# A Winograd-style convolution with mixed weights: taps laid out by output half, steps ordered one by one

### Which function is being tuned?

```python
# x: (16, 256, 56, 56) f32, weight: (K=4, 256, 256, 3, 3), att_w: (4, 256), att_b: (4,)
def layer(x):
    v = gn(x)                     # group norm, 32 groups of 8 channels
    pooled = jnp.mean(v, axis=(2, 3))
    att = sigmoid(pooled @ att_w.T + att_b)
    agg_w = jnp.einsum('nk,kocij->nocij', att, weight)   # one 3x3 kernel per sample
    out = jax.vmap(conv_one)(v, agg_w)                   # 3x3, stride 1, padding 1
    return x + out
```

### What does the change do?

The taps, their transform U and the mix tiles are laid out by output half o instead of input half c, so that tiles 0 to 3 and half of tile 4 make all taps of output half 0. The largest magnitude is found per output half in the first sample, each half with its own scale. A transform of VectorE is split in a beginning (T) and an end (E), and each of these, each small operation of the statistics and each take has a place of its own in the order. The first part of a sample's groups stands in the epoch of the sample before, and the mixes stand between groups. GpSimd runs one all-reduce at the start, and the last input piece of sample 0 is loaded in two DMAs. The amount of transform work, of groups and of mixes is the same.

TensorE:

```diff
             def mix_tile(n, m):
-                if m == 0:
+                if MIXES[0][(n, m)] == n * TAKES + 1:
                     pe.wait_ge(att_ready, n + 1)
...
             def group(n, k, o):
                 if chunk == 0:
-                    pe.wait_ge(u_lo, count(U_LO, n, [(c, j) for c in range(CT)]))
+                    pe.wait_ge(u_lo, reached(U_LO, n, [(o, j)]))
...
             def epoch(n, more):
-                group(n, 0, 0)
...
                 group(n, 7, 0)
-                group(n, 7, 1)
                 group(n, 8, 0)
                 group(n, 8, 1)
-                if more:
+                group(n, 9, 1)
+                if more:
+                    mix_tile(n + 1, 1)
                     mix_tile(n + 1, 0)
-                    mix_tile(n + 1, 1)
                     mix_tile(n + 1, 2)
+                group(n, 9, 0)
+                if more:
+                    mix_tile(n + 1, 5)
                     mix_tile(n + 1, 3)
                     mix_tile(n + 1, 4)
-                    mix_tile(n + 1, 5)
+                group(n, 10, 0)
+                if more:
+                    mix_tile(n + 1, 8)
+                group(n, 11, 1)
+                if more:
                     mix_tile(n + 1, 6)
+                group(n, 11, 0)
+                if more:
                     mix_tile(n + 1, 7)
-                    mix_tile(n + 1, 8)
-                group(n, 9, 0)
-                group(n, 9, 1)
-                group(n, 10, 0)
                 group(n, 10, 1)
-                group(n, 11, 0)
-                group(n, 11, 1)
+                if more:
+                    group(n + 1, 0, 0)
+                    group(n + 1, 1, 0)
+                    group(n + 1, 2, 0)
+                    group(n + 1, 3, 0)
+                    group(n + 1, 0, 1)
...
+                    group(n + 1, 7, 1)
...
             mix_tile(0, 4)
+            mix_tile(0, 6)
             mix_tile(0, 5)
-            mix_tile(0, 6)
+            mix_tile(0, 8)
             mix_tile(0, 7)
-            mix_tile(0, 8)
             keep_clock(72)
             group(0, 0, 0)
+            group(0, 1, 0)
             group(0, 2, 0)
+            group(0, 3, 0)
             group(0, 0, 1)
```

In the first sample the mixes of sample 1 are three runs of three tiles. The prologue of VectorE:

```diff
+            first_weigh()
+            norm_too(0, 0, 0, 1)
+            w_max(1)
+            v_begin(0, 0, 0, 3)
             attention(0)
-            v_pair(0, 0, 0, 3)
-            w_max(4)
-            v_pair(0, 0, 0, 1)
+            v_end(0, 0, 0, 3)
+            v_end(0, 0, 0, 4)
+            d_last(0)
+            v_begin(0, 0, 0, 1)
+            w_max(3)
+            v_end(0, 0, 0, 1)
+            w_bound(0)
+            v_low(0, 0, 3)
             v_low(0, 0, 4)
...
+            w_scale(0)
+            u_begin(0, 0, 1)
             v_low(0, 0, 1)
-            w_bound()
-            u_pair(0, 0, 1)
-            w_scale()
-            unscales()
+            u_end(0, 0, 1)
+            u_end(0, 0, 2)
+            unscales(0)
```

More of the change, by code:

```diff
@@ L62, with places @@
       -PA ** 3 * UNSCALE / F_A, -UNSCALE / F_B, UNSCALE / F_A, PB ** 3 * UNSCALE / F_B)
-E_FIRST = [
[3 rows of a table removed]
-]
-E_LATER = [
[3 rows of a table removed]
-]
-E_ORDER = (E_FIRST, E_LATER)
+def places(first, later, last=None, has=None):
+    order = []
+    for n in range(N):
+        now = last if last and n == N - 1 else later
+        for ahead, *item in (first if n == 0 else now):
+            sample = ahead if n == 0 else n + ahead
+            if sample < N and (has is None or has(sample, *item)):
+                order.append((sample, *item))
+    return {item: i + 1 for i, item in enumerate(order)}, order
@@ new lines @@
+GROUPS_AT_FIRST = [
[5 rows of a table added]
+]
+GROUPS_AT_LATER = [
[3 rows of a table added]
+]
+GROUPS_AT = places(GROUPS_AT_FIRST, GROUPS_AT_LATER)
+MIXES_FIRST = [
+    (0, 0), (0, 1), (0, 2), (0, 3), (0, 4), (0, 6), (0, 5), (0, 8), (0, 7), (1, 2), (1, 1), (1, 0), (1, 5), (1,
+    4), (1, 3), (1, 8), (1, 6), (1, 7)
+]
+MIXES_LATER = [
+    (1, 1), (1, 0), (1, 2), (1, 5), (1, 3), (1, 4), (1, 8), (1, 6), (1, 7)
+]
+MIXES = places(MIXES_FIRST, MIXES_LATER)
+E_MADE_FIRST = [
[6 rows of a table added]
+]
+E_MADE_LATER = [
[3 rows of a table added]
+]
+E_MADE = places(E_MADE_FIRST, E_MADE_LATER)
@@ L93 @@
 ]
 U_LO_LATER = [
-    (0, 1), (0, 2), (1, 1), (1, 3), (1, 2), (0, 3), (1, 4), (1, 0), (0, 0), (0, 4), (1, 5), (0, 5)
-]
-U_LO = (U_LO_FIRST, U_LO_SECOND, U_LO_LATER)
+    (1, 0, 3), (1, 0, 1), (1, 0, 2), (1, 0, 4), (1, 1, 1), (1, 1, 4), (1, 1, 3), (1, 1, 2), (1, 0, 5), (1, 1,
+    0), (1, 1, 5), (1, 0, 0)
+]
+U_LO = places(U_LO_FIRST, U_LO_LATER)
+TAKES_DVE_FIRST = [
+    (0, "other", 2, 0), (0, "other", 3, 0), (0, "other", 2, 1), (0, "other", 3, 1), (0, "edge", 4, 1), (0,
+    "rows", 3, 0), (0, "edge", 5, 0), (0, "edge", 5, 1), (0, "rows", 3, 1), (0, "edge", 4, 0), (0, "other", 9,
+    1), (0, "other", 8, 0), (0, "other", 9, 0), (0, "edge", 10, 0), (0, "other", 8, 1), (0, "rows", 9, 0), (0,
+    "edge", 11, 0), (0, "edge", 11, 1), (0, "edge", 10, 1), (0, "rows", 9, 1), (1, "other", 2, 1), (1, "other",
+    3, 0), (1, "other", 2, 0), (1, "other", 3, 1)
+]
@@ new lines @@
+TAKES_DVE_LATER = [
+    (0, "edge", 5, 0), (0, "edge", 5, 1), (0, "edge", 4, 1), (0, "rows", 3, 1), (0, "rows", 3, 0), (0, "edge",
+    4, 0), (0, "other", 8, 0), (0, "other", 9, 0), (0, "other", 9, 1), (0, "other", 8, 1), (0, "edge", 10, 0),
+    (0, "rows", 9, 0), (0, "edge", 11, 0), (0, "rows", 9, 1), (0, "edge", 11, 1), (0, "edge", 10, 1), (1,
+    "other", 3, 0), (1, "other", 3, 1), (1, "other", 2, 1), (1, "other", 2, 0)
+]
+TAKES_DVE_LAST = [
+    (0, "edge", 5, 0), (0, "edge", 5, 1), (0, "edge", 4, 1), (0, "rows", 3, 1), (0, "rows", 3, 0), (0, "edge",
+    4, 0), (0, "other", 8, 0), (0, "other", 9, 0), (0, "other", 9, 1), (0, "other", 8, 1), (0, "rows", 9, 0),
+    (0, "rows", 9, 1), (0, "edge", 10, 0), (0, "edge", 10, 1), (0, "edge", 11, 0), (0, "edge", 11, 1)
+]
@@ L166, with is_split @@
-NA, ND, NS = len(TAKES_ACT_LATER), len(TAKES_DVE_LATER), len(SUMS_LATER)
+    (1, "x", 0, 1), (1, "sq", 1, 1), (1, "x", 0, 0), (1, "sq", 1, 0), (1, "sq", 0, 1), (1, "x", 1, 0), (1, "sq",
+    0, 0), (1, "x", 1, 1)
+]
+SUMS = places(SUMS_FIRST, SUMS_LATER)
+TILES = (
+    (0,), (0,), (0,), (0,), (0, 1), (1,), (1,), (1,), (1,),
+)
+PART = 512
+TAKES = len(TILES)
+SPLIT = ((8, 7), (6, 5), (4, 3), (2, 1), (0,))
+def is_split(n, at):
+    return n < len(SPLIT) and at < len(SPLIT[n])
+W_HI_FIRST = [
+    (0, 0), (0, 1)
+]
@@ L167 @@
+W_HI_LATER = [
+    (0, 1), (0, 0)
+]
+W_HI = places(W_HI_FIRST, W_HI_LATER, None, is_split)
+W_LO_FIRST = [
+    (0, 0), (0, 1)
+]
+W_LO_LATER = [
+    (0, 1), (0, 0)
+]
+W_LO = places(W_LO_FIRST, W_LO_LATER, None, is_split)
+FULL, REST = divmod(WG, PART)
+assert CT * REST == PART
 EB = 4
-PART = 512
-FULL, REST = divmod(WG, PART)
-assert CT == 2 and CT * REST == PART and NE % EB == 0
+NS = 8
 MIX_BANKS = 3
-TAKES = CT * FULL + 1
-TILE_TAKES = (FULL + 1, TAKES)
 SLAB = JT * PART
+WS_SUMMED = [0, 2, 4, 8, 6]
@@ new lines, in conv_kernel @@
+        ex1 = small[:, 3:4]
+        weighed = small[:, 4:8]
+        logit = small[:, 8:12]
+        ws_all = small[:, 12:16]
+        sums8 = small[:, 16:20]
+        nk = small[:, 20:22]
+        total = small[:, 22:24]
+        own = small[:, 24:26]
+        off_sq = small[:, 26:28]
+        rstd = small[:, 28:30]
+        shift = small[:, 30:32]
+        off = small[:, 32:34]
+        sq = small[:, 34:36]
+        std0 = small[:, 36:38]
+        rs0 = small[:, 38:40]
+        quo = small[:, 40:42]
@@ new lines, in conv_kernel @@
+        std = small[:, 42:44]
+        pooled = small[:, 44:46]
+        spare = small[:, 46:47]
+        att = small[:, 47:48]
+        warm = small[:, 48:50]
+        us_first = small[:, 50:58]
+        us_all = small[:, 58:66]
+        attw_flat = small[:, 66:74]
+        sums_flat = small[:, 74:90]
+        ws_first = early[:, 0:4]
+        first_zero = early[:, 4:7]
+        first_one = early[:, 7:10]
+        us_row = early[:, 10:18]
+        first_row = early[:, 18:21]
+        wtop_all = early[:, 21:22]
@@ L365, in bank, with reached, taps_of, slot_used @@
             return pS[:, 0:U] if beside(k, o) else pM[:, CT * (k % 2) + o, 0:U]
-        def count(orders, n, items):
-            order = of(orders, n)
-            return n * len(order) + max(order.index(item) for item in items) + 1
-        def done_in(n, groups):
-            order = of(GROUP_ORDER, n)
-            return n * GROUPS + max(order.index(g) for g in groups) + 1
-        def act_count(n, takes):
-            order = of(TAKES_ACT, n)
-            return n * NA + max(order.index(t) for t in takes) + 1
-        def dve_count(n, takes):
-            order = TAKES_DVE_LAST if n == N - 1 else of(TAKES_DVE, n)
-            return n * ND + max(order.index(t) for t in takes) + 1
+        def reached(table, n, items):
+            return max(table[0][(n, *item)] for item in items)
+        def taps_of(n, o):
```

(334 more changed lines are left out.)

1128 lines of the change are left out of this document (546 added, 582 removed), and 34 rows, old and new, of tables (E_FIRST, E_LATER, E_MADE_FIRST, E_MADE_LATER).

### Where does the old version spend its time?

How to read it: one execution, slowest core, us unless ns; L and a number is a source line. 1 busy time by engine, 2 the same in 40 slices (tenths; PEclk the granted TensorE clock), 3 DMA queues, 4 the chain that set the end, 5 groups by cost and what they waited for, 6 DMA issues and landing times.

```text
span 1293.8 us, 22659 instructions
## 1 busy us (share of the span) xinstructions
PE 1257.1 (97%) x8612; PEld 724.6 (56%) x8612; DVE 1182.8 (91%) x1791; ACT 952.0 (74%) x1540; POOL 73.5 (6%) x99
## 2 busy tenths in 40 slices
PE   2899999999999999999999999999999999999999
PEld 0455555555555555555555555555555555555555
DVE  6999999999999998989989898998989999898993
ACT  4986796977968687786868778777786868768531
POOL 0000000000000000000000000000000000000000
PEclk9999999999999999999999999999999999999999
DMA  9315645457454545535355553545535355553345
GB/s 379 127 66 154 184 109 141 159 151 218 107 133 126 148 135 154 153 76 140 96 150 154 130 133 92 132 129 154 153 76 145 95 149 151 154 126 81 92 110 146
DMA packets 31212, 178.15 MB, mean 138 GB/s; under 512 B 3712, under 2 KB 4224, under 8 KB 28800
## 3 DMA queue, kind: packets, MB, share of 16 engines
q1 hardware_dynamic: 20880, 117.49, 24.6%
q0 software_dynamic: 8928, 49.78, 22.7%
q10 hardware_dynamic: 1296, 9.44, 1.7%
HBM read 115.87 MB, written 51.38 MB: 129 GB/s over the span
## 4 chain that ended last, share of the span: by engine, by line
PE 70%; DVE 11%; ACT 8%; DMA 5%; issue 5%; SPq 0%; DVEq 0%; ACTq 0%; POOL 0%
PE pM L503 56%; PE pS L503 8%; PE pG L474 6%; DMA X<-x_cols_dram 3%; DMA X<-x_flat_dram 3%; ACT X L1105 2%; DVE E L663 2%; ACT Vs L1047 1%; DVE T L626 1%; DVE Us L676 1%; DVE Vs L681 1%; DVE T L657 1%; DVE E L649 1%; ACT unused L1136 1%; DVE X L792 1%
## 5 line engine op out<-in xcount | busy, mean ns | idle before, releaser
L503 PE MATMUL pM<-Vs,Us 128*128 128x385 f16 (+1 forms) x6048 | 1008.7, 328 | 4.7 <-DVE Us L676 2.3
L503 PEld LDWEIGHTS pM<-Vs,Us 128*128 128x128 f16 x6048 | 590.3, 98 | 416.2 <-issue 13.3
L1047 ACT CAST Vs<-E 128x784 f16<-128x784 f32 x192 | 159.0, 842 | 129.8 <-PE pM L503 52.2
L626 DVE SCALAR_TENSOR_TENSOR T<-X 128x784 f32<-128x784 f32 x192 | 180.3, 967 | 17.6 <-ACT X L1105 16.2
L681 DVE TENSOR_TENSOR Vs<-E,Vs 128x784 f16<-128x784 f32 x192 | 182.5, 968 | 1.9 <-ACT Vs L1047 1.8
L1062 ACT ACTIVATE Us<-E 128x768 f16<-128x768 f32 x120 | 97.7, 838 | 91.1 <-DVE E L663 90.7
L503 PE MATMUL pS<-Vs,Us 128*128 128x385 f16 (+1 forms) x864 | 150.0, 328 | 0.7 <-ACT TA L1075 0.7
L474 PE MATMUL pG<-W,D 128*32 128x512 f16 (+1 forms) x1628 | 104.2, 411 | 28.1 <-DVE D L762 24.1
L649 DVE SCALAR_TENSOR_TENSOR E<-T 128x784 f32<-128x784 f32 x128 | 119.1, 972 | 2.2
L1136 ACT ACTIVATE unused<-X,small 128x784 int8<-128x784 f32 x120 | 113.8, 948 | 7.4
L663 DVE SCALAR_TENSOR_TENSOR E<-G,T 128x768 f32<-128x768 f32 x128 | 117.0, 955 | 2.2
(11 more groups left out here) (89 smaller groups left out, 687.6 us busy)
## 6 DMA issues: line engine op xcount, KB each, us to landing
X<-x_cols_dram SPq DMA_DIRECT2D x64, 840.0 KB, 5.8
X<-x_flat_dram POOLq DMA_DIRECT2D x62, 784.0 KB, 8.0
out_dram<-X SPq DMA_DIRECT2D x62, 784.0 KB, 4.1
W<-w_dram SPq DMA_DIRECT2D x9, 1024.0 KB, 19.4
G<-W ACTq DMA_DIRECT2D x9, 1024.0 KB, 7.3
X<-x_flat_dram SPq DMA_DIRECT2D x2, 784.0 KB, 4.9
out_dram<-X SPq DMA_DIRECT2D x2, 392.0 KB, 3.3
out_dram<-X SPq DMA_DIRECT2D x4, 196.0 KB, 2.7
```

The source lines that it names most:

```text
L503: mm = pe.matmul(bank(k, o)[:, TR * first:TR * last], Us[:, j, a, c, o, kx, :], v_in(j, b, c, kx), start=(at < 2 and i == 0), stop=(i == 3 ...
L626: return dve.scalar_tensor_tensor(out=dst, in0=a, scalar=scale, in1=d, op0=ALU.mult, op1=ALU.add)
L1047: act.copy(v_out(j, 0), e_buf(n, ("V", chunk, j))).then_inc(v_hi, 1)
```

### How long did it take before?

| | before |
|---|---|
| median of 3 runs | 1295.03 us |
| span of the profiled execution | 1293.8 us |
| PE busy | 1257.1 us (97%) |
| DVE busy | 1182.8 us (91%) |
| ACT busy | 952.0 us (74%) |
| POOL busy | 73.5 us (6%) |
| L503, matmuls of the groups (pM and pS) | 1158.7 us |
| L474, matmuls of the mixes | 104.2 us |

### Did it help?

Change in run time: +14.6%.

The changed kernel takes 1484.54 us (median of 4 runs, 1482.74 to 1485.45) against 1295.14 us before: a ratio of 1.1462, 95% interval 1.1446 to 1.1478. It is 189 us slower.

A forecast was written before the change was run, and what follows sets the result against it. TensorE was taken to bound the kernel, 1257.1 us of a 1293.8 us span. 1295.0 + 10.3 - 4.5 + 1.1 gave about 1302 us; predicted 1301.5 us, 8 times in 10 within 1295.5 to 1305.

The forecast's parts named there:

- only three things count: On TensorE, only what it executes, how it begins and how the last group is taken out change the time.
- The price of the runs of mixes: On TensorE, mixes split into runs between groups: 57 more runs at 0.18 us each, +10.3 us.
- The beginning: At the start, first group at 50 to 52 us as before, 2.33 us gap gone; with later short waits about -4.5 us.
- The end: Behind the last group, two takes of about 0.56 us each on VectorE instead of one of 0.63 us: +1.1 us.

### Why was the prediction wrong?

**The main cause, which the prediction did not have.** The changed order puts ScalarE's squares of the next sample's last input piece ahead of the take that frees a PSUM bank. ScalarE works down its list, so the take waits for a load that it has nothing to do with (in the sample shown, ScalarE stood for it for 12.78 us). TensorE stood still for 149.9 us in 14 samples, and lost 27.9 us more to a lower granted clock behind these waits (0.66 to 0.82 of full speed in the 8 us behind each). With these squares alone moved back behind the takes the kernel fell from 1484.5 to 1308.4 us; with them (and the sums of one piece that had landed long since, which they need) moved forward in the kernel before, that one rose from 1294.8 to 1543.0 us (one run). This both takes the cause away and brings it about. The place of a sample's two last takes, behind which the piece is loaded, is not the cause: with these takes moved ahead of some 4.5 us of VectorE's work, the changed kernel still took 1476.9 us (one run).

**The step that failed.** The prediction said that "only three things count": what TensorE executes, how it begins, how it ends. In this it put new waits of TensorE inside the samples at nothing, and its only reason was that the groups followed each other without idle time before the change; measured were 149.9 us of them. The absence of idle time was no property of the kernel, but one of ScalarE's order. ScalarE's first uses of the last piece in one sample of the kernel before, the last two loads of that input, and the page's line of the sums of all pieces:

```profile
240.84 0.84 ACT L1123 ACTIVATE unused<-X 128x784 int8<-128x784 f32 x1
...
242.87 0.95 ACT L1136 ACTIVATE unused<-X,small 128x784 int8<-128x784 f32 x1
```

```profile
229.59 4.05 SPq L399 DMA_DIRECT2D X<-x_cols_dram  x2
```

```profile
L1123 ACT ACTIVATE unused<-X 128x784 int8<-128x784 f32 x120 | 102.2, 852 | 14.0 <-DMA X<-x_cols_dram 11.5
```

The sums of the last piece (240.8) and its squares (242.9) came 28 and 30 us behind the end of the last group of the sample before (212.8, six groups of 2.96 us behind 195.0). Its load is the second of the two, issued at 233.3, and lands some 25 us behind that end (an estimate: it took 4.4 us in the traces of the changed kernel). So the margin was about 3 us; the new order put the squares at 12 us. One piece earlier there was no margin at all: in ten samples ScalarE already stood, 11.5 us in all and 2.7 us at most, at the sums of the piece that lands before the last one. The prediction followed the order of TensorE, and that of VectorE at the beginning and the end; ScalarE's order is not in it. The numbers were there: the landing chain (add, store, load) and the place of each first use of an input piece.

**The range.** It ended at 1305 us; no alternative on the slow side beyond that was thought of.

**The price of the runs of mixes.** Forecast: 0.18 us for each run (mix tiles standing together, of narrow matmuls) between full-width groups, +10.3 us. That each run has a price was right, and its size a little low: with the squares moved back behind the takes, a sample takes 78.02 us instead of 77.13 with four more runs, 0.22 us each, 12.5 us in 14 samples. With two of the runs merged an undisturbed sample took 77.57 us. No run shows the 0.18 us of the sum; what the runs showed in its place is 0.22 us for the change from a group to mix tiles and back. In the lines to the earlier trace rows 0.10 us of it stand ahead of the lone tile (3.06 us from the group's start to the tile's, where a group is 2.96) and 0.12 us behind it (0.76 us to the next group's start, where a tile inside a run is 0.64). The traces do not show what the time goes into. But merging the runs did not shorten the kernel (1308.0 against 1308.4 us), so as a saving the term was worth nothing there.

**The beginning.** Forecast: mixes end near 38 to 39 us, first group at 50 to 52, a gain of 4.5 us with later short waits. Measured: mixes end at 40.5, since the attention came at 25.3 instead of 24.1 us; first group at 52.2. The first fourteen groups, which took from 51.8 to 97.1 us before, ran at full pace, 2.96 us each, and were done at 52.2 + 14 x 2.96 = 93.6: a gain of 3.5 us. The step holds in kind; its gain was put 1.0 us too high, and the mixes ended 1.5 us later than forecast.

**The end.** Forecast: +1.1 us for two more takes behind the last group. Measured: from the end of the last group to the end of the span 4.3 us instead of 3.1: +1.2. The step holds.

**The rest.** With the squares moved back, the kernel is 13.6 us above before. The runs (+12.5), the end (+1.2) and the beginning (-3.5) give +10.2. For the other 3.4 us there are the short waits of TensorE (5.6 us, against 2.0 us before outside its first fourteen groups) and the one extra run of the first sample (0.2 us). So the change without its one misplaced item would have been slower too, by 1.0%, near the forecast's 1301.5 us but above its range.

### What carries over to other kernels?

When a change reorders an engine's list, follow every item that waits for a DMA, and compare when it comes due with when its data can land, counted from the same event (here the end of the sample's last group); the squares, off the critical path in themselves, stood for 12.78 us in the sample shown, and the take behind them with them. An idle-free critical engine says nothing on the margin of the others: here ScalarE read the last piece some 3 us behind its landing, and TensorE showed nothing of that. Nor did it show that ScalarE already stood for the piece before that in ten samples. And move work on one engine only together with the items on others that free its buffers: all nine mixes put in one run on TensorE alone, meant to save 11 us, cost 48.

### What did the runs show of the hardware?

- A DMA add issued by GpSimd followed the one before it by 7.3 us (0.88 us of instruction, 6.4 us of issue) with nothing to wait for that the profile shows. The second of two such adds took 8.5 us when it started 7.3 us behind the first, and 6.8 us when it started 9.2 us behind it. So two takes moved ahead of some 4.5 us of VectorE's work shortened the waits of TensorE by only 5.4 us in 14 samples.
- After 10.3 us without work TensorE ran the next 8 us at a mean granted clock of 0.71 of full speed and the 12 us after them at 1.00; over 14 such waits the idle time of TensorE cost a fifth more than it lasted (27.9 us on 149.9).
- A lone mix tile of twelve 32-column matmuls between two groups takes 0.86 us instead of the 0.64 us it takes within a run.
